# A recommendation model's forward pass: a rebuilt start, work moved across chunk boundaries, and the last chunk's layer 2 with its weights stationary

## The edit

1. **Weights at the start.** `lo` of pieces 0 to 13 is no longer taken from two SBUF operands. PE multiplies `hi` by a rounded identity (`hi_back`, new L709, two products of 512 columns for each piece, 28 in all) into `acc` or `turned`, and DVE subtracts that PSUM bank, in two halves. Pieces 14 and 15 are subtracted from SBUF in parts of 256 columns. The indices of the first halves are made first; the order of copies and of PE's list at the start is another; `bot_parts` uses only the `turned` banks.
2. **Pairs by halves.** `dots` and the scratch tensor are laid out by halves, and each half is written and read back by itself as soon as it is there. The lots and dot products of the next chunk stand earlier in PE's list: half 1's dot products stand ahead of layer 2.
3. **Boundaries.** Layer 2 is 48 products of 256 columns in every chunk but the last. `turn2(c, 1)`, layer 3 and layer 4 of chunk c stand among the layer-0 products of chunk c+1.
4. **Layers 3 and 4.** Layer 3 has its weights stationary: eight fp32 products of 128 columns, output already turned; ACT adds the bias. Layer 4 is two fp32 products with one output row; `y4` is one partition of 128 floats, so the write to `out` has one contiguous piece of 512 bytes where it had 128 pieces of 4.
5. **Layer 2 of the last chunk.** `layer2_turned`: the weights are stationary and the 128 samples move; 96 products of 128 columns into `feat`, no `copy_out`, no `turn2`; ACT adds the bias and applies relu.

The core of the diff:

```diff
             def weight_lo(n):
 
                 raw_, hi, lo = pieces[n]
-                dve.wait_ge(s_wh, n + 1)
-                nc.vector.tensor_tensor(lo, raw_, hi.bitcast(F32), ALU.subtract).then_inc(s_wl, 1)
+                for x in range(2):
+                    if n < BACK:
+                        cols = slice(x * NB, (x + 1) * NB)
+                        dve.wait_ge(s_wb, 2 * n + x + 1)
+                        ins = nc.vector.tensor_tensor(lo[:, cols], raw_[:, cols], back_bank(n, x), ALU.subtract)
+                    else:
+                        dve.wait_ge(s_wh, n + 1)
+                        for at in range(x * NB, (x + 1) * NB, LO_COLS):
+                            cols = slice(at, at + LO_COLS)
+                            ins = nc.vector.tensor_tensor(lo[:, cols], raw_[:, cols], hi[:, cols].bitcast(F32),
+                                                          ALU.subtract)
+                    ins.then_inc(s_wl, 1)
 
...
+            def hi_back(n):
+
+                if n == 0:
+                    pe.wait_ge(s_identr, 1)
+                    pe.wait_ge(s_h0, 2)
+                if n == UPPER:
+                    pe.wait_ge(s_prea, PARTS // 2)
+                    pe.wait_ge(s_pred, PARTS // 2)
+                pe.wait_ge(s_wh, n + 1)
+                for x in range(2):
+                    after(pe, s_wl, 2 * (n - 1) + x + 1)
+                    nc.tensor.matmul(back_bank(n, x), ident_r, pieces[n][1][:, x * NB:(x + 1) * NB],
+                                     start=True, stop=True).then_inc(s_wb, 1)
...
+            def layer2_turned(m, ks, lo_ready=None):
+
+                for k in ks:
+                    src, at = k // 4, slice((k % 4) * P, (k % 4 + 1) * P)
+                    cols = slice(m * P, (m + 1) * P)
+                    dst = feat_bank(m)[:, 0:P]
+                    nc.tensor.matmul(dst, w2h[:, k, cols], yh[:, src, at], start=(k == 0), stop=False)
+                    nc.tensor.matmul(dst, w2l[:, k, cols], yh[:, src, at], start=False, stop=False)
+                    if lo_ready is not None:
+                        pe.wait_ge(*lo_ready)
+                        lo_ready = None
+                    ins = nc.tensor.matmul(dst, w2h[:, k, cols], yl[:, src, at], start=False, stop=(k == T1 // P - 1))
+                    if k == T1 // P - 1:
+                        ins.then_inc(s_l[2], 1)
...
+            def layer3_block_of(c, m, ks):
+
+                for k in ks:
+                    pe.wait_ge(s_y2, 2 * c + (k + 1 if c == CHUNKS - 1 else 2))
+                    ins = nc.tensor.matmul(layer3_block(c, m), w3[:, k, m * P:(m + 1) * P], y2T[:, k, :],
+                                           start=(k == 0), stop=(k == T2 // P - 1))
+                if k == T2 // P - 1:
+                    ins.then_inc(s_l[3], 1)
...
+            def layer4(c):
+
+                for m in range(T3 // P):
+                    pe.wait_ge(s_y3, 2 * c + m + 1)
+                    ins = nc.tensor.matmul(turned[1][0:1, 0:P], w4[:, m:m + 1], y3T[:, m, :],
+                                           start=(m == 0), stop=(m == T3 // P - 1))
+                ins.then_inc(s_l4, 1)
...
+                sp.dma_start(flat(out, c * P, [[P, 1], [1, P]]), y4[:]).then_inc(s_out, 16)
...
+                for h in range(HALVES):
+                    scratch_out(c, h)
+                    pairs_back(c, h)
...
                 layer0(c, 0, 0)
+                if c > 0:
+                    turn2(c - 1, 1)
                 layer0(c, 0, 1)
                 layer0(c, 0, 2, end=True)
+                if c > 0:
+                    layer3(c - 1)
                 layer0(c, 1, 0)
                 layer0(c, 1, 1)
                 turn(0, c, 0)
+                if c > 0:
+                    layer4(c - 1)
                 layer0(c, 1, 2, end=True)
...
                 if not end:
                     turn_lot(c + 1, 1, 0)
-                upper(1, 1, 4)
-                upper(1, 1, 5)
+                layer1(c, 1, 4)
+                if not end:
+                    turn_lot(c + 1, 1, 1)
+                layer1(c, 1, 5)
+                if not end:
+                    turn_lot(c + 1, 1, 2)
+                    turn_lot(c + 1, 1, 3)
                 turn(1, c, 0)
-                upper(1, 1, 6)
-                upper(1, 1, 7)
-                if first:
-                    pe.wait_ge(s_wl, total)
+                layer1(c, 1, 6)
+                layer1(c, 1, 7)
+                if not end:
+                    dots_of(c + 1, 1)
+                if c == 0:
                     pe.wait_ge(s_w3, 16)
                 if end:
-                    layer2_in_halves(c)
-                else:
-                    turn_lot(c + 1, 1, 1)
-                    upper(2, 0, 0, hi_ready(1, c, 0))
+                    layer2_turned(0, range(0, 4), hi_ready(1, c, 0))
                     turn(1, c, 1)
-                    turn_lot(c + 1, 1, 2)
-                    turn_lot(c + 1, 1, 3)
-                    upper(2, 0, 1)
-                    dots_of(c + 1, 1)
-                    upper(2, 0, 2)
-                    upper(2, 0, 3)
-                    upper(2, 0, 4, hi_ready(1, c, 1))
-                    upper(2, 0, 5)
-                    upper(2, 0, 6)
-                    upper(2, 0, 7)
-                    turn2(c, 0)
-                    turn2(c, 1)
-                layer3(c)
+                    for m in range(1, T2 // P):
+                        layer2_turned(m, range(0, 4))
+                    layer2_turned(0, range(4, 8), hi_ready(1, c, 1))
+                    layer2_turned(1, range(4, 8))
+                    layer2_turned(2, range(4, 8))
+                    for m in range(T3 // P):
+                        layer3_block_of(c, m, range(0, 2))
+                    layer2_turned(3, range(4, 8))
+                    for m in range(T3 // P):
+                        layer3_block_of(c, m, range(2, 4))
+                    return
+                layer2(c, 0, range(0, 2), hi_ready(1, c, 0))
+                turn(1, c, 1)
+                layer2(c, 0, range(2, 4))
+                layer2(c, 1, range(0, 4))
+                layer2(c, 0, range(4, 8), hi_ready(1, c, 1))
+                layer2(c, 1, range(4, 6))
+                turn2(c, 0)
+                layer2(c, 1, range(6, 8))
```

440 lines of the change are left out of this document (234 added, 206 removed).

## The program it belongs to

```python
def _mlp(x, Ws, bs):
    for W, b in zip(Ws, bs):
        x = relu(x @ W + b)
    return x
bot_out = _mlp(dense_x, [bw0, bw1, bw2], [bb0, bb1, bb2])              # 512x13 -> 512 -> 256 -> 128
gathered = stack([emb[t][sparse_x[:, t]] for t in range(26)], axis=1)  # 512 x 26 x 128
features = concatenate([bot_out[:, None, :], gathered], axis=1)        # 512 x 27 x 128
Z = einsum('bnd,bmd->bnm', features, features)
x = concatenate([bot_out, Z[:, LI, LJ]], axis=1)                       # 128 + 351 = 479 columns
return _mlp(x, [tw0, tw1, tw2, tw3, tw4], [tb0, ..., tb4])             # 479 -> 1024 -> 1024 -> 512 -> 256 -> 1
```

## Baseline

| | us |
|---|---|
| median of 3 runs | 201.32 (199.91 to 203.97) |
| the profiled execution's own time | 198.74 |
| its span, first to last instruction | 196.9 |
| PE busy in the span | 160.8 (82%) |
| POOL busy | 104.4 (53%) |
| DVE busy, ACT busy | 76.2 (39%), 63.0 (32%) |
| mean granted clock of PE | 0.932 of 2.4 GHz |

### One profiled run, no edit

How to read it: one execution, slowest core, us unless ns; L and a number is a source line. 1 busy time by engine, 2 the same in 40 slices (tenths; PEclk the granted TensorE clock), 3 DMA queues, 4 the chain that set the end, 5 groups by cost and what they waited for, 6 DMA issues and landing times.

```text
span 196.9 us, 3841 instructions
## 1 busy us (share of the span) xinstructions
PE 160.8 (82%) x1676; PEld 117.2 (60%) x1676; DVE 76.2 (39%) x134; ACT 63.0 (32%) x96; POOL 104.4 (53%) x112
## 2 busy tenths in 40 slices
PE   2999789362399997987999979699997989999920
PEld 1334367241278776664886756488875856888810
DVE  3040699557526034412622332156144325214120
ACT  0653885638402241413132332322153221102100
POOL 4777878777877777777777777777100000000000
PEclk9999979965569999999999999999999999999985
DMA  3999996226383222263442226336100320000000
GB/s 127 337 372 359 390 314 244 55 45 114 92 341 85 53 57 53 57 128 93 46 55 57 54 54 111 103 53 48 35 3 0 47 66 0 0 0 3 0 0 0
DMA packets 8916, 19.95 MB, mean 101 GB/s; under 512 B 3138, under 2 KB 4670, under 8 KB 8664
## 3 DMA queue, kind: packets, MB, share of 16 engines
q1 hardware_dynamic: 5428, 12.88, 20.3%
q0 software_dynamic: 3328, 6.82, 17.5%
q10 hardware_dynamic: 144, 0.00, 0.0%
HBM read 18.26 MB, written 1.44 MB: 100 GB/s over the span
## 4 chain that ended last, share of the span: by engine, by line
PE 53%; POOL 13%; DMA 12%; DVE 6%; issue 6%; ACT 3%; SPq 2%; DVEq 0%; ACTq 0%
POOL rows L327 13%; PE acc L626 13%; PE acc L630 12%; PE acc L627 12%; PE feat L620 6%; DMA pair_scratch<-dots 6%; PE feat L606 4%; PE turned L689 4%; DMA pairs<-pair_scratch 4%; ACT featT L351 2%; DVE featT L472 2%; DMA rows<-in_emb,index 1%; DVE dots L487 1%; DVE dots L486 1%; PE acc L725 1%
## 5 line engine op out<-in xcount | busy, mean ns | idle before, releaser
L327 POOL DMA_INDIRECT rows<-in_emb,index x104 | 103.2, 992 | 33.3 <-issue 31.1
L351 ACT COPY featT<-feat 128x512 f32<-128x512 f32 x16 | 17.1, 1068 | 33.7 <-PE feat L606 33.7
L626 PE MATMUL acc<-w1h,y_split 128*128 128x512 f32 x64 | 27.3, 426 | 0.0
L630 PE MATMUL acc<-w1h,y_split 128*128 128x512 f32 x64 | 25.5, 398 | 0.0
L627 PE MATMUL acc<-w1l,y_split 128*128 128x512 f32 x64 | 25.0, 390 | 0.0
L606 PE MATMUL feat<-ident,rows 128*128 128x128 f32 x104 | 17.1, 286 | 8.4 <-DMA rows<-in_emb,index 8.2
L606 PEld LDWEIGHTS feat<-ident,rows 128*128 128x128 f32 x104 | 12.7, 144 | 14.3 <-DMA rows<-in_emb,index 10.1
L364 ACT ACTIVATE y_split<-turned 128x512 fp32r<-128x512 f32 x16 | 9.7, 603 | 35.5 <-PE turned L689 35.5
L518 DVE SCALAR_TENSOR_TENSOR y_split<-turned,y_split 128x512 fp32r<-128x512 f32 x16 | 11.1, 692 | 24.4 <-ACT y_split L364 24.4
L472 DVE COPY featT<-feat 128x512 f32<-128x512 f32 (+1 forms) x16 | 11.6, 726 | 21.2 <-PE feat L606 21.2
L626 PE MATMUL acc<-w0h,xh 117*128 117x512 f32 (+1 forms) x24 | 11.5, 481 | 7.4 <-ACT xh L370 7.2
(11 more groups left out here) (88 smaller groups left out, 212.2 us busy)
## 6 DMA issues: line engine op xcount, KB each, us to landing
w1r<-in_w SPq DMA_DIRECT2D x8, 512.0 KB, 14.6
w2r<-in_w SPq DMA_DIRECT2D x4, 512.0 KB, 7.3
rows<-in_emb,index POOLq DMA_INDIRECT x104, 3.8
w0r<-in_w_pairs SPq DMA_DIRECT2D x3, 512.0 KB, 8.3
...
```

The costliest lines, as they stand in the source:

```text
L327: pool.indirect_dma_start(rows[:, i, :], None, table, bass.IndirectOffsetOnAxis(ap=index[:, c, i:i + 1], axis=0)).then_inc(s_gather[LOTS * ...
L351: nc.scalar.copy(*lot_out(h, j)).then_inc(s_fa, 1)
L626: nc.tensor.matmul(dst, ah, wh, start=first, stop=False)
L630: return nc.tensor.matmul(dst, al, wh, start=False, stop=end)
```

## A guess before measuring

PE's own work was taken as the bound from 52.66 us on. Terms -1.0 - 3.2 - 5.2 + 6.7 - 4.5 = -7.2 took the span from 196.9 to 189.7, giving a median of 194.0 us, range 188 to 202.

## Timing with the edit

Faster: a run takes 4.8% less time than it did.

The changed kernel took 190.98 us (median of 4 runs, 190.09 to 192.11), the kernel before 202.15 in the same session (199.91 to 203.97): ratio 0.952, 95% interval 0.942 to 0.963. The profiled execution took 190.09 with a span of 188.2, against 198.74 and 196.9 before. A second profiled execution of the changed kernel, unaltered, came later, with a ratio of 0.959 (0.943 to 0.974) and a span of 190.4. Chunk 3's first layer-0 product stands between 152.09 (the first) and 156.76 (the wide variant, profiled in the slower of its two runs). The start differs by up to 1.6 us among them and a middle stage by up to 1.5, and that is the grain of all that follows.

A forecast was written before the change was run, and what follows sets the result against it.

The forecast's parts named there:

- Start: Up to chunk 0's layer 0 (52.66 us): gathers gain, DVE subtractions cost more; -1.0, between -3.5 and +3.
- Chunk stage 0: From chunk 0's first layer-0 product to chunk 1's: 38.25 to 33.0 us, including +2.4 for the lower clock; -5.2.
- Stages 1 and 2: Between the layer-0 starts of chunks 1, 2 and 3: layer 2 covers the way to layer 0; 33.5 each, -3.2.
- rival D: Chunk boundaries give nothing, PE is held up as before: stages 0 to 2 unchanged, +8.4, 202.5 us; chance 0.06.
- Last stage: From chunk 3's first layer-0 product: 96 turned products at 0.118, deferred work, shorter tail; 28.35 to 35.0 us, +6.7.
- Rival A: Last chunk's turned layer 2: a narrow fp32r product costs what 512 columns cost, 0.228; +10.6, 204.7 us; chance 0.13.
- C: Rival: in the turned layer 2 the load hides, 0.059 per product; -5.6, 188.3 us; chance 0.06.
- Write: Writing the result at the end: one piece of 512 bytes lands in 2.5 us where 128 pieces took 7.0; -4.5.
- Rival B: Clock stays low some 15 us into chunk 0, 24 more products at 0.43; +4.9, 199 us; chance 0.10.

The follow-up runs named there:

- the wide variant: Changed kernel, but the turned layer 2 moves a sample's high and low parts in one product of 256 columns, 64 products for 96; two runs, 187.85 and 192.02 us.
- the three variants with the same code: Changed kernel with the last chunk's layer 2 in halves (0.935), high and low parts moved in one product (187.85, 192.02 us), or output as 128 pieces (0.985).
- the variant without the trip: Changed kernel, but no rounded weight goes through PE and PSUM; DVE subtracts from SBUF for all 16 pieces; ratio 0.957 to the kernel before.

## Review

### Why the prediction was right, and where its sum was off

The sum gave 189.7 for the span, 188.2 was measured, and 190.4 in the repeat; the median forecast was 194.0 and came out at 191.0. That the sum is so near is in part luck: against the first profile the start was 3.2 worse than forecast, and the four other terms together were 4.6 better. Term by term:

- **Start**: -1.0 was forecast, +2.2 measured (+2.6 in the repeat). This is the step that failed. The gathers' part of its gain was right, chunk 0's last one was issued 3.0 us earlier for 3.1; but I let it pass on to the dot products whole, less 1.5 for DVE, and they began 0.3 earlier in the first profile and 0.3 to 0.9 later in the four other executions, because PE's list and ACT's `hi` came between (above). Two further costs were missing. PE stopped for 1.6 inside the dots (their end 45.79 for 44.57, +1.2), which the trace of before could not tell me, since it has no such stop anywhere. And I called the 28 added products hidden by idle time ahead of layer 0: there was 4.59 us of it (above), but the six bottom products had to wait for the accumulators that pieces 10 and 11 pass through, and so ran behind them, between the pairs and layer 0 (+0.9 from the end of the dots to the mark). The work fitted into the gap; its order did not. And 1.2 GHz was granted from 47.9 to 54.8, that is nearly up to the mark.
- **Chunk stage 0**: -5.2 forecast, -7.2 measured. I left it 2.4 of low clock; but 1.2 GHz ended at about 54.8, behind 5.1 us of products without a gap, the ones that delayed layer 0. The waits were 0.4 where I had 1.9, and PE's own work 30.6 where my list had 28.7, so these two misses nearly cancel. Start and stage 0 belong together: they were forecast at -6.2 and gave -5.1, -4.3 in the repeat and -2.8 to -3.0 in the three variants with the same code.
- **Stages 1 and 2**: -3.2 forecast, -3.9 measured, -2.5 in the repeat. My reason was right, cover for the way to layer 0: idle time fell from 3.9 to 0.8 and from 2.1 to 0.2 us, and PE's busy time did not fall (33.2 to 33.2, 31.1 to 32.1). The make-up of the sum was off: I had 1.9 of waits for each stage, with the way at its old length of 7.6, which the halves' faster write made 6.6, and I had 31.6 of work. So rival D's "the way itself gets no shorter" was wrong too. And I priced a boundary by its wait alone: in D, boundaries that give nothing left stages 0 to 2 as before (108.5), and with the dots back in their old place they took 110.2, with the low clock behind two of the three waits. I had the clock only in chunk 0.
- **Last stage**: +6.7 forecast, +6.2 measured. The 0.118 per turned product was 0.111, by the load, 0.7 less for the 96; the tail was forecast at 3.0 and took 2.9. Undoing it gave 4.0 back, against 5.6 - 1.1 = 4.5 in my terms. Rival A (0.228) and C (0.059) are out, and the wide variant shows why C looked possible: the columns do take only 0.055, and the load doesn't hide. One of my two readings for 0.11 as the load's price was wrong, though. The four loads of 0.46 at 40.22 I took for ones at the lower clock, but the granted clock was still 1.00 there until about 40.55. In 46 to 48, where it reads 0.50, four such loads took 0.71, from 46.95. So a load does get dearer at the lower clock; the last stage, at 1.00 throughout, was not touched by it.
- **Write**: -4.5 forecast, -5.9 measured. 5.1 of it is the number of pieces; 0.8 is left to the rest of the change, the one partition among it; my comparison with `small_in`, which is read in 128 pieces in 2.0, didn't bear on a write of pieces of 4 bytes, and with 1.5 from its issue to the end of the span (the view gives no landing for it) the one piece was below my lower bound of 2.0.

Rival B, a clock that stays low in chunk 0, did not come true. Nor did it in the variant without the trip, whose clock was low until 57.6: that is six us into chunk 0 and not fifteen, near the five that my own sum had left, and stage 0 took 34.49.
